# Eight layers of linear attention, gated by experts: where VectorE's routing operations stand in its order

## The chip, the cores and the metric

The kernel runs on the eight cores of one Trainium2 chip. Every core runs the same program on its own input: four cores share a sequence of 1024 tokens, each holds all of it and writes 256 tokens of the result. The cores don't talk to each other. The metric is the device time of the slowest core in microseconds, median of several runs.

Engines in the rows: PE is TensorE (PEld its weight loads), DVE is VectorE, ACT is ScalarE, POOL is GpSimd, SP issues the DMAs.

## What is computed

```python
xn = layernorm(x)                       # 1024 tokens of 128
s = xn
for i in range(8):                      # eight layers
    residual = s
    Q = elu(s @ Wq[i] + bq[i]) + 1      # 16 heads of 64: 8 blocks of 128 columns
    K = elu(s @ Wk[i] + bk[i]) + 1
    V = s @ Wv[i] + bv[i]
    KV, sumK = (K * V).sum(tokens), K.sum(tokens)
    att = Q * KV / (Q * sumK + 1e-6)
    s = norm(gelu(att @ Wo[i] + bo[i]) + residual, ln1[i])
    h = gelu(gelu(s @ W1[i] + b1[i]) @ W2[i] + b2[i])
    s = norm(h + s, ln2[i])
# experts: on the 256 own tokens of xn
p = softmax(xn @ gw + gb)               # 32 experts in 8 groups of 4
keep the 4 groups with the largest sum of their two best, then the 4 best experts
y = sum over experts of weight * (silu(xn @ w1 + b1) * (xn @ w3 + b3)) @ w2 + b2, and a shared expert
out = x + s * silu(y)
```

## The kernel before

**Halves and blocks.** The state is kept transposed (128 features by 1024 tokens) and worked on in two halves of 512 tokens, a and b. A layer has 8 blocks of 128 columns, for each half one product for keys, queries and values. For exact enough products each fp32 operand is split into an upper and a lower part (state_h and state_l, y_h and y_l, wk_h and wk_l and so on), and three products are summed in a bank.

**One layer on the engines.** TensorE multiplies k, q and v into banks. ScalarE takes the exponential of k and q, GpSimd clips and scales the query's (curve_q, line 1107, 128x512), VectorE joins exponential and linear branch (phi_k, line 696; phi_q, line 714) and multiplies and sums keys by values (kv, line 705). When all keys of blocks 4 to 7 are there, VectorE adds their sums and bounds them (sum_k, guard, lines 721 and 724), ScalarE takes the logarithm (ln_c) and then the tanh of all queries, and the output products follow. Then come the norms, for each half and twice a layer: a centred product, ScalarE's square (line 1046), VectorE's split of the square (sq1 and sq2, lines 832 and 836), a product for the variance, ScalarE's logarithm and exponential (1054, 1059), and VectorE's norm (line 865, into mid for the first, state for the second). Of mid VectorE makes upper and lower part (mid_hi, mid_lo: lines 875 and 879), which the up products (1265 to 1269) wait for; of state it makes state_h and state_l (lines 888 and 892), which the next layer's products wait for. VectorE and GpSimd also split the next layer's weights there (905 to 917 on VectorE, 1064 on GpSimd).

**The order.** Each engine works through its own written list of steps (DVE_ORDER for VectorE, ACT_ORDER and so on), once for each layer; a step with a trailing `-` belongs to the layer before. In time it is strictly that list: an engine does nothing out of order, and waits on semaphores where an operand isn't there.

**Choosing the experts.** The generator `routing()` yields 40 small VectorE operations, one at a time, in a chain: each waits through `route` (line 535) for the one before. The first five (logits) come behind the first layer's bias_y. ScalarE then takes the exponential of the logits (prob). The other 35 are put between the steps of VectorE's list. Their names in the rows: tot, prob, hi, lo, first, second, score (sum of the two best of a group), above, equal, keep, drop, masked (groups chosen), best (largest values), more, tie, col, cw (the weights). They are of 128x1 to 128x128 elements. The result cw is read by TensorE (line 1294) in the second layer, behind its output products. Before the change, two of them stand ahead of each step from the first mid norm of half a in the first layer on, until none is left; the last one stands between the square splits of the first layer's second norm.

**Ahead of phi_q and after.** In the second layer VectorE's list begins with phi_k steps and, between them, the second norm of the first layer's half b (sq2_hi_b-, sq2_lo_b-, norm2_b-, state_hi_b-, state_lo_b-).

Of the kernel before, what the change touches and what calls it, by code (L numbers as in the profile page):

```python
# [53 lines left out]

def recurrent_attention_gated_by_experts(nc: bass.Bass, t: dict, out: bass.AP):
    _, TB, D = t["x"].shape
    S = TB * P
    OWN = out.shape[0]
# [15 lines left out]
    with ExitStack() as whole:  # L74
# [69 lines left out]
        with ExitStack() as c:  # L144
# [175 lines left out]
            def parse(step):  # L320
                late = len(step) - len(step.rstrip("-"))
                name = step.rstrip("-")
                half = None
                if name[-2:] in ("_a", "_b"):
                    name, half = name[:-2], "ab".index(name[-1])
                kind, _, block_ = name.partition(":")
                return kind, int(block_) if block_ else None, half, late
# [7 lines left out]
            def steps(cycle, last):  # L335

                for newest in range(LAST):
                    for step in cycle:
                        kind, b, h, late = parse(step)
                        if newest >= late:  # L340
                            yield from numbered(kind, newest - late, h, b)
                for step in last:
                    kind, b, h, late = parse(step)
                    yield from numbered(kind, LAST - late, h, b)
# [46 lines left out]
            for fill in steps(PE_ORDER, PE_LAST):  # L391
                kind, layer, h, b = fill
# [12 lines left out]


            *_, TURN_A, TURN_B = bank_opened_by
            turn_ps = [banks[TURN_A], banks[TURN_B]]
            idle_ps = turn_ps[1]
# [119 lines left out]
            def _(v):  # L529
# [141 lines left out]
                v.wait_ge(opened, n_opened[0])  # L671

                next_of = routing()
                routing_on = logits_next = False
                for at_step, (kind, layer, h, b) in enumerate(steps(DVE_ORDER, DVE_LAST)):
                    if at_step in late_opening:
# [5 lines left out]
                        for _ in range(LOGIT_STEPS):  # L682
                            next(next_of)
                    if routing_on:
                        for _ in range(2):
                            next(next_of, None)
                    logits_next = (kind, layer) == ("bias_y", 0)
                    routing_on = routing_on or (kind, h) == ("norm1", 0)
# [701 lines left out]
```

## Time and profile before

| | |
|---|---|
| median of 3 runs | 582.07 us (581.78 to 582.15) |
| profiled execution | 582.13 us, span of the slowest core 580.1 us (the others 578.2 to 579.0) |
| busy: PE, DVE, ACT, POOL | 550.4, 483.3, 514.2, 282.9 us |
| chain that ended last | ACT 35%, DVE 30%, issue 16%, PE 15%, POOL 3% |
| steps in it | ACT L933 (table loads) 12%, ACT query L1014 10%, DVE phi_k L696 10%, DVE query L714 6% |

The span is the time from the first to the last instruction of a core. Matmuls are pipelined, so TensorE's busy time counts overlaps. The chain that ended last goes back from the last instruction, at each step to what released it. A line of time gives each operation's start and length; where the operation behind it does not depend on it, it starts shortly before the end of the one ahead, so lengths overlap.

### The profile page before, as it was taken

The page shows a single profiled execution, that of the slowest core. Times are in us where ns is not written, and L with a number is a line of the kernel's source. Part 1 is how long each engine was busy: PE and PEld are TensorE (multiplying, and loading weights), DVE is VectorE, ACT ScalarE, POOL GpSimd, SP SyncE. Part 2 cuts the span into 40 slices and gives each one's busy share as a digit, 9 for nine tenths or more (in the row PEclk, how much of TensorE's full clock was granted, in tenths as well). Part 3 has the DMA queues.
Part 4 walks back from the last instruction along what each step waited for, and adds up shares of the span by engine and source line. Part 5 has one row for each costly group of instructions (what it writes and reads, how often), then busy time and mean ns, then how long its engine had stood idle before and what let it go on. Part 6 is the DMA issues. An engine that isn't in the chain of part 4 may idle for free.

```text
span 580.1 us, 7527 instructions; the slowest of 8 cores (578.2 to 580.1 us)
## 1 busy us (share of the span) xinstructions
PE 550.4 (95%) x2022; PEld 365.8 (63%) x2022; DVE 483.3 (83%) x1219; ACT 514.2 (89%) x793; POOL 282.9 (49%) x190
## 2 busy tenths in 40 slices
PE   7899969999999999999999999999999999999995
PEld 7576435774567755577455774567746677466784
DVE  5889696996789977999779996899968999688962
ACT  2699968899999999999999999998999989998685
POOL 2697202993139821498215972159721596213210
PEclk9899998999999999999999999999999999999999
DMA  7017004001050010140102301033000320012000
GB/s 214 19 47 252 20 0 122 25 1 60 7 139 7 1 37 1 34 139 1 37 0 68 107 5 33 1 69 104 7 31 0 70 104 2 0 65 76 2 0 10
DMA packets 15610, 27.79 MB, mean 48 GB/s; under 512 B 2320, under 2 KB 4816, under 8 KB 15312
## 3 DMA queue, kind: packets, MB, share of 16 engines
q1 hardware_dynamic: 15568, 27.31, 16.2%
q8 instruction: 16, 0.26, 0.2%
q14 instruction: 26, 0.21, 0.1%
HBM read 27.14 MB, written 0.16 MB: 47 GB/s over the span
## 4 chain that ended last, share of the span: by engine, by line
ACT 35%; DVE 30%; issue 16%; PE 15%; POOL 3%; ACTq 0%; DVEq 0%; POOLq 0%
ACT L933 12%; ACT query L1014 10%; DVE phi_k L696 10%; DVE query L714 6%; DVE phi_k L705 4%; ACT y L1054 2%; ACT y L1059 2%; ACT query L1001 2%; POOL query L1107 2%; PE bank L1265 2%; PE bank L1152 2%; ACT y L1041 2%; PE bank L1269 2%; PE bank L1158 2%; PE bank L1266 2%
## 5 line engine op out<-in xcount | busy, mean ns | idle before, releaser
L1107 POOL TENSOR_SCALAR query<-query 128x512 int32<-128x512 f32 x112 | 217.2, 1959 | 45.1 <-ACT query L996 45.1
L1198 PE MATMUL bank<-query,wo_scaled 128*128 128x512 f32 (+1 forms) x240 | 105.3, 580 | 0.0
L989 ACT ACTIVATE phi_k<-bank,bias_k_steps 128x512 int32<-128x512 f32 x128 | 87.1, 688 | 14.9 <-PE bank L1158 13.8
L933 ACT ACT_TABLE_LOAD x76 | 97.5, 1283 | 1.3
L696 DVE SCALAR_TENSOR_TENSOR phi_k<-bank,bias_k,phi_k 128x512 f32<-128x512 f32 x128 | 92.2, 742 | 3.8 <-ACT phi_k L989 3.3
L996 ACT ACTIVATE query<-bank,table_f 128x512 f32<-128x512 f32 (+1 forms) x120 | 79.2, 675 | 10.8 <-PE bank L1158 10.5
L714 DVE SCALAR_TENSOR_TENSOR query<-bank,bias_q,query 128x512 f32<-128x512 f32 (+1 forms) x120 | 85.1, 724 | 1.6 <-POOL query L1107 1.5
L705 DVE CUSTOM_DVE_ANT_0 phi_k<-phi_k,bank 128x512 f32<-128x512 f32 x128 | 85.2, 679 | 1.2 <-PE bank L1158 1.0
L1064 POOL TENSOR_TENSOR wv_l<-raw_v,wv_h 128x512 fp32r<-128x512 f32 x16 | 22.7, 1416 | 114.5 <-DVE wv_h L905 113.4
L1014 ACT ACTIVATE query<-query,half_ln_c 128x512 f32<-128x512 f32 (+1 forms) x120 | 74.2, 696 | 0.3 <-DVE half_ln_c L729 0.2
L1198 PEld LDWEIGHTS bank<-query,wo_scaled 128*128 128x128 f32 x240 | 44.7, 190 | 42.0 <-issue 32.1
L1001 ACT ACTIVATE query<-query 128x512 f32<-128x512 f32 (+1 forms) x120 | 69.9, 612 | 0.9 <-DVE query L714 0.9
L1275 PE MATMUL bank<-hidden,ff 128*128 128x512 f32 (+1 forms) x120 | 55.1, 583 | 0.5
L1152 PE MATMUL bank<-state_h,wv_h 128*128 128x512 f32 x128 | 53.3, 416 | 2.2 <-DVE part_kv L705 1.0
L1152 PE MATMUL bank<-state_h,wq_h 128*128 128x512 f32 (+1 forms) x120 | 48.8, 406 | 6.3 <-DVE state_h L888 3.2
L1152 PE MATMUL bank<-state_h,wk_h 128*128 128x512 f32 x128 | 51.9, 406 | 1.4 <-DVE state_h L888 0.5
L1158 PE MATMUL bank<-state_l,wk_h 128*128 128x512 f32 x128 | 50.8, 397 | 0.1
L1158 PE MATMUL bank<-state_l,wv_h 128*128 128x512 f32 x128 | 50.8, 397 | 0.0
L1153 PE MATMUL bank<-state_h,wv_l 128*128 128x512 f32 x128 | 50.8, 397 | 0.0
L1153 PE MATMUL bank<-state_h,wk_l 128*128 128x512 f32 x128 | 50.5, 395 | 0.0
L1037 ACT ACTIVATE hidden<-bank,table_g 128x512 f32<-128x512 f32 (+1 forms) x60 | 40.1, 674 | 10.1 <-PE bank L1269 9.0
L1158 PE MATMUL bank<-state_l,wq_h 128*128 128x512 f32 (+1 forms) x120 | 47.4, 395 | 0.3
(195 smaller groups left out, 989.0 us busy)
## 6 DMA issues: line engine op xcount, KB each, us to landing
raw_k<-in_wqkv SPq DMA_DIRECT2D x16, 256.0 KB, 5.9
raw_q<-in_wqkv SPq DMA_DIRECT2D x16, 256.0 KB, 6.6
raw_v<-in_wqkv SPq DMA_DIRECT2D x16, 256.0 KB, 6.5
wo<-in_wo SPq DMA_DIRECT2D x16, 256.0 KB, 2.9
w<-in_w SPq DMA_DIRECT2D x1, 2176.0 KB, 13.4
up<-in_ff SPq DMA_DIRECT2D x8, 256.0 KB, 5.1
ff<-in_ff SPq DMA_DIRECT2D x8, 256.0 KB, 6.6
spread<-weight_columns SPq DMA_DIRECT2D x10, 192.0 KB, 3.6
```

Of the source, the lines that this page charges most:

```text
L696: v.scalar_tensor_tensor(out=place, in0=bank_of("k", b, h)[:, :], scalar=bias_k1[:, layer, b:b + 1], in1=place.bitcast(I32), op0=ALU.add, ...
L705: v.tensor_tensor_reduce(place[:, :], place[:, :], bank_of("v", b, h)[:, :], 1.0, 0.0, ALU.mult, ALU.add, part_kv[:, h, b:b + 1]).then_inc ...
L714: v.scalar_tensor_tensor(out=place, in0=bank_of("q", b, h)[:, 0:n], scalar=bias_q1[:, layer, b:b + 1], in1=place.bitcast(I32), op0=ALU.add ...
L933: sc.preload_act_table_set(name)
L989: sc.activation(phi_k[u % RING_K][:, :].bitcast(I32), bank_of("k", b, h)[:, :], ACT.Exp, scale=1.0 / K_STEPS, bias=bias_k_steps[:, layer, ...
L1001: sc.activation(query[u % RING_Q][:, 0:n], query[u % RING_Q][:, 0:n], ACT.Ln, bias=Q_FLOOR)\
L1014: sc.activation(query[u % RING_Q][:, 0:n], query[u % RING_Q][:, 0:n], ACT.Tanh, scale=0.5, bias=half_c[:, b:b + 1]).then_inc(tanh_done, 1)
L1107: pool.tensor_scalar(place.bitcast(I32), place, 1.0, Q_STEPS, ALU.min, ALU.mult)\
L1152: pe.matmul(o, w_h[m][g][:, cols], state_h[:, at], start=True, stop=False)
L1153: pe.matmul(o, w_l[m][g][:, cols], state_h[:, at], start=False, stop=False)
L1158: pe.matmul(o, w_h[m][g][:, cols], state_l[:, at], start=False, stop=True).then_inc(ready, 1)
L1198: pe.matmul(bank_of(kind, 0, h)[:, 0:n], wg[:, b, :], query[u % RING_Q][:, 0:n], start=(b == 0), stop=(b == CB - 1)).then_inc(out_done[h], 1)
```

## The change

A table ROUTING_AT says how many routing operations stand ahead of a step, by kind of step and layer. In the first layer (and for first-layer steps that run late, within the second) three stand ahead of the upper part of each square split (sq1_hi, sq2_hi) and ahead of each norm, once the first mid norm is done. From the second layer on one stands ahead of each kv and each phi_q step, and three ahead of its own late square split and norm. A late step is counted by the layer it belongs to. No operation is added, removed or changed, and the other engines' lists are the same.

```diff
--- before.py
+++ after.py
@@ -671,6 +671,7 @@
                 v.wait_ge(opened, n_opened[0])
 
                 next_of = routing()
+                ROUTING_AT = {"sq1_hi": 3, "norm1": 3, "sq2_hi": 3, "norm2": 3}, {"kv": 1, "phi_q": 1, "sq2_hi": 3, "norm2": 3}
                 routing_on = logits_next = False
                 for at_step, (kind, layer, h, b) in enumerate(steps(DVE_ORDER, DVE_LAST)):
                     if at_step in late_opening:
@@ -682,7 +683,7 @@
                         for _ in range(LOGIT_STEPS):
                             next(next_of)
                     if routing_on:
-                        for _ in range(2):
+                        for _ in range(ROUTING_AT[min(layer, 1)].get(kind, 0)):
                             next(next_of, None)
                     logits_next = (kind, layer) == ("bias_y", 0)
                     routing_on = routing_on or (kind, h) == ("norm1", 0)
```

VectorE, first layer, from the first mid norm on. The names: mid is the normed state, y_h and y_l its parts or those of the sum or square, the operations of line 535 are routing. Before:

```order
L865 SCALAR_TENSOR_TENSOR mid<-bank,table_g,y 128x512
L535 TENSOR_REDUCE tot<-prob 128x2
L535 RECIPROCAL tot<-tot 128x2
L875 TENSOR_SCALAR y_h<-mid,table_g 128x512
L535 TENSOR_TENSOR prob<-prob,tot 128x64
L535 TENSOR_TENSOR hi<-prob 128x32
L879 SCALAR_TENSOR_TENSOR y_l<-mid,table_g,y_h 128x512
L535 TENSOR_TENSOR lo<-prob 128x32
L535 TENSOR_TENSOR first<-hi 128x16
L807 SCALAR_TENSOR_TENSOR y<-state,zero,y 128x512
L535 TENSOR_TENSOR second<-hi 128x16
L535 TENSOR_TENSOR lo<-lo 128x16
```

After:

```order
L866 SCALAR_TENSOR_TENSOR mid<-bank,table_g,y 128x512
L876 TENSOR_SCALAR y_h<-mid,table_g 128x512
L880 SCALAR_TENSOR_TENSOR y_l<-mid,table_g,y_h 128x512
L808 SCALAR_TENSOR_TENSOR y<-state,zero,y 128x512
L824 CAST y_h<-y 128x512
L912 TENSOR_SCALAR wq_h<-raw_q 128x512
L828 TENSOR_TENSOR y_l<-y,y_h 128x512
L535 TENSOR_REDUCE tot<-prob 128x2
L535 RECIPROCAL tot<-tot 128x2
L535 TENSOR_TENSOR prob<-prob,tot 128x64
L833 CAST y_h<-y 128x512
L837 TENSOR_TENSOR y_l<-y,y_h 128x512
```

Before, five steps and seven routing operations stand in twelve rows: two ahead of each step behind the mid norm. After, nine steps and three routing operations: the mid's split, the sum of half b and its split follow one another, and `tot` and its two successors stand ahead of the upper part of the square.

VectorE, first layer, around the mid norm of half b (the row `mid<-bank,table_g,y`). Before:

```order
L905 CAST wv_h<-raw_v 128x512
L535 MAX best<-masked 128x8
L535 TENSOR_TENSOR more<-masked,best 128x64
L917 SCALAR_TENSOR_TENSOR wq_l<-raw_q,wq_h 128x512
L535 TENSOR_TENSOR tie<-masked,best 128x2x32
L535 TENSOR_TENSOR cw<-masked,best 128x64
L865 SCALAR_TENSOR_TENSOR mid<-bank,table_g,y 128x512
L535 TENSOR_REDUCE col<-more 128x2
L535 TENSOR_SCALAR col<-col 128x2
L875 TENSOR_SCALAR y_h<-mid,table_g 128x512
```

After:

```order
L906 CAST wv_h<-raw_v 128x512
L918 SCALAR_TENSOR_TENSOR wq_l<-raw_q,wq_h 128x512
L535 TENSOR_TENSOR hi<-prob 128x32
L535 TENSOR_TENSOR lo<-prob 128x32
L535 TENSOR_TENSOR first<-hi 128x16
L866 SCALAR_TENSOR_TENSOR mid<-bank,table_g,y 128x512
L876 TENSOR_SCALAR y_h<-mid,table_g 128x512
L880 SCALAR_TENSOR_TENSOR y_l<-mid,table_g,y_h 128x512
```

The four routing operations ahead of the mid norm in the rows before and the two behind it have left this place; `hi`, `lo` and `first` stand ahead of the norm, in one group behind the split of wq.

VectorE, start of the second layer (query with bias_q is phi_q, the ISA rows are kv; y_h and y_l are the square split of the first layer's second norm, half b). Before:

```order
L696 SCALAR_TENSOR_TENSOR phi_k,part_k<-bank,bias_k,phi_k 128x512 x2
L832 CAST y_h<-y 128x512
L836 TENSOR_TENSOR y_l<-y,y_h 128x512
L714 SCALAR_TENSOR_TENSOR query<-bank,bias_q,query 128x512
L696 SCALAR_TENSOR_TENSOR phi_k,part_k<-bank,bias_k,phi_k 128x512
L705 ISA phi_k,part_kv<-phi_k,bank 128x512
L705 ISA part_kv 128x1
L714 SCALAR_TENSOR_TENSOR query<-bank,bias_q,query 128x512
L696 SCALAR_TENSOR_TENSOR phi_k,part_k<-bank,bias_k,phi_k 128x512
```

After:

```order
L697 SCALAR_TENSOR_TENSOR phi_k,part_k<-bank,bias_k,phi_k 128x512 x2
L535 TENSOR_TENSOR equal<-equal,earlier 128x128
L535 TENSOR_TENSOR above<-above,equal 128x128
L535 TENSOR_REDUCE keep<-above 128x16
L833 CAST y_h<-y 128x512
L837 TENSOR_TENSOR y_l<-y,y_h 128x512
L535 TENSOR_SCALAR keep<-keep 128x16
L715 SCALAR_TENSOR_TENSOR query<-bank,bias_q,query 128x512
L697 SCALAR_TENSOR_TENSOR phi_k,part_k<-bank,bias_k,phi_k 128x512
L535 TENSOR_SCALAR drop<-keep 128x16
L706 ISA phi_k,part_kv<-phi_k,bank 128x512
L706 ISA part_kv 128x1
```

Three routing operations now stand ahead of the square split, and one ahead of phi_q and of kv. In all twenty-three have moved into the second layer: this group of three, another (best, best, more) ahead of the state norm, and seventeen single ones, the last ahead of the kv step of block 6, half a.

## Rows read from the trace of the kernel before

**Rows 1.** Busy by stage: length, PE, PEld, DVE, ACT, POOL busy us (count), clock, DMA

```profile
71.50:99.10 27.60, 21.69 (x64) 11.93 (x64) 21.55 (x62) 20.36 (x26) 3.45 (x3) 0.94 0.18 34
99.10:128.40 29.30, 28.93 (x122) 22.30 (x121) 29.16 (x73) 27.04 (x47) 27.38 (x15) 1.00 0.11 41
148.00:170.40 22.40, 21.21 (x73) 12.85 (x72) 17.41 (x33) 21.11 (x28) 3.80 (x3) 1.00 0.18 37
```

**Rows 2.** All waits of VectorE, 99.1 to 128.4 us: total, times, longest

```profile
DVE phi_k L696 <- ACT phi_k L989: 0.6, 1, 0.6
```

**Rows 3.** VectorE's line of time, second layer's last guard: start, length, operation, idle before

```profile
127.85 0.53 DVE L724 TENSOR_SCALAR guard<-sum_k 128x4 f32<-128x4 f32 x1
```

**Rows 4.** ScalarE's line of time, the logarithm behind that guard

```profile
128.42 0.21 ACT L1008 ACTIVATE ln_c<-guard 128x4 f32<-128x4 f32 x1 [0.17 <-DVE guard L724]
```

**Rows 5.** VectorE's line of time, norms of the first layer

```profile
71.48 0.75 DVE L865 SCALAR_TENSOR_TENSOR mid<-bank,table_g,y 128x512 f32<-128x512 f32 x1 [1.34 <-ACT y L1059]
...
81.47 1.29 DVE L535 TENSOR_TENSOR more<-masked,best 128x64 f32<-128x64 f32 x1
...
83.68 0.74 DVE L865 SCALAR_TENSOR_TENSOR mid<-bank,table_g,y 128x512 f32<-128x512 f32 x1
...
94.52 0.75 DVE L865 SCALAR_TENSOR_TENSOR state<-bank,table_g,y 128x512 f32<-128x512 f32 x1 [2.26 <-ACT y L1059]
...
95.83 0.75 DVE L892 SCALAR_TENSOR_TENSOR state_l<-state,table_g,state_h 128x512 fp32r<-128x512 f32 x1
...
99.10 0.75 DVE L696 SCALAR_TENSOR_TENSOR phi_k<-bank,bias_k,phi_k 128x512 f32<-128x512 f32 x1 [0.64 <-ACT phi_k L989]
```

**Rows 6.** VectorE's line of time, norms of the second layer

```profile
148.00 0.75 DVE L865 SCALAR_TENSOR_TENSOR mid<-bank,table_g,y 128x512 f32<-128x512 f32 x1 [1.20 <-ACT y L1059]
...
153.37 0.43 DVE L832 CAST y_h<-y 128x512 fp32r<-128x512 f32 x1 [1.22 <-ACT y L1046]
...
156.81 0.75 DVE L865 SCALAR_TENSOR_TENSOR mid<-bank,table_g,y 128x512 f32<-128x512 f32 x1 [1.02 <-ACT y L1059]
...
161.80 0.43 DVE L832 CAST y_h<-y 128x512 fp32r<-128x512 f32 x1 [1.11 <-ACT y L1046]
...
165.83 0.75 DVE L865 SCALAR_TENSOR_TENSOR state<-bank,table_g,y 128x512 f32<-128x512 f32 x1 [0.95 <-ACT y L1059]
...
170.42 0.75 DVE L696 SCALAR_TENSOR_TENSOR phi_k<-bank,bias_k,phi_k 128x512 f32<-128x512 f32 x1 [0.25 <-ACT phi_k L989]
```

**Rows 7.** TensorE's line of time, first up products of half b, both layers

```profile
85.25 0.47 PE L1265 MATMUL bank<-y_h,up_h 128*128 128x512 f32 x1 [2.15 <-DVE y_h L875]
...
158.93 0.47 PE L1265 MATMUL bank<-y_h,up_h 128*128 128x512 f32 x1 [0.17 <-ACT y L1041]
...
159.47 0.39 PE L1269 MATMUL bank<-y_l,up_h 128*128 128x512 f32 x1
```

**Rows 8.** Busy time by stage, one microsecond behind that gap

```profile
88.00:89.00 1.00, 1.00 (x2) 0.81 (x3) 0.29 (x2) 0.39 (x2) 0.00 (x0) 0.50 0.00 0
```

**Rows 9.** Busy by stage, routing operations alone (line 535): length, DVE busy us (count), clock

```profile
77.20:81.45 4.25, 2.02 (x9) 1.00 0.00 0
...
82.80:90.10 7.30, 2.81 (x13) 0.81 0.00 0
```

**Rows 10.** GpSimd's line of time, norms of the second layer

```profile
155.28 1.65 POOL L1064 TENSOR_TENSOR wv_l<-raw_v,wv_h 128x512 fp32r<-128x512 f32 x1 [11.19 <-DVE wv_h L905]
```

**Rows 11.** VectorE's line of time, a single routing operation and the next step

```profile
89.78 0.22 DVE L535 TENSOR_TENSOR cw<-cw,prob 128x64 f32<-128x64 f32 x1
89.92 0.68 DVE L836 TENSOR_TENSOR y_l<-y,y_h 128x512 fp32r<-128x512 f32 x1
```

**Rows 12.** GpSimd's line of time, two query curves of the second layer

```profile
107.12 2.09 POOL L1107 TENSOR_SCALAR query<-query 128x512 int32<-128x512 f32 x1
...
127.75 1.92 POOL L1107 TENSOR_SCALAR query<-query 128x512 int32<-128x512 f32 x1 [0.43 <-ACT query L996]
```

**Rows 13.** VectorE's line of time, the state's lower part of half b

```profile
109.28 1.06 DVE L892 SCALAR_TENSOR_TENSOR state_l<-state,table_g,state_h 128x512 fp32r<-128x512 f32 x1
```


## The prediction, made before the changed kernel was run

> **What bounds the kernel now.** I read the busy time by stage first, then the waits of VectorE in its full stage and what ends it, then VectorE's line of time through the norms of the first two layers, side by side.
>
> The 35 small operations that choose the experts now stand in the first layer, two ahead of every VectorE step from the first mid norm on. Two stages have to be kept apart. In the norms (71.5 to 99.1 us) VectorE is busy 21.55 of 27.60 us and TensorE's clock is at 0.94 of full speed [rows 1]; nothing there is saturated, but the work is one chain from engine to engine, so an operation of VectorE costs what it delays the step behind it. In the key and query steps of the second layer (99.1 to 128.4 us) VectorE is busy 29.16 of 29.30 us [rows 1], and its only wait is 0.6 us, at the first phi_k [rows 2]. At its end stands the guard, for which ScalarE's ln_c waits 0.17 us [rows 3, 4] and behind that the tanh steps. So every operation put in there moves the end.
>
> **What the first layer gains.** The second layer runs the same norms with no routing in them, so it is the model. From the start of the first mid norm to the first phi_k the first layer takes 99.10 - 71.48 = 27.62 us [rows 5], the second 170.42 - 148.00 = 22.42 us [rows 6], although it does three shared steps of the experts beside them. Difference 5.20 us. By place: first mid norm to second mid norm 12.20 against 8.81 us (3.39 less), second mid norm to first state norm 10.84 against 9.02 us (1.82 less), and from there 4.58 against 4.59 us [rows 5, 6]. That is where the pairs stand now: in the first stretch the mid and its split, the sum of half b and its squares are each held back by two, and `more` alone took 1.29 us [rows 5].
>
> In the second stretch 2.15 us of idle TensorE (it waited for y_h, up:0_b) were followed by a window at 0.50 of full speed, that is 1.2 GHz [rows 7, 8]. The second layer had no such window (clock 1.00 [rows 1]); there the same product waited 0.17 us, for ScalarE [rows 7]. The 5.20 us hold this window too. In the changed first layer the products of the experts that fill the gap in the second layer are missing, so TensorE still idles there, if for less than the 2.15 us; I take full speed, and keep the other case as a rival.
>
> The twelve operations that stay in the first layer stand in four groups of three:
> - ahead of square split b (tot, reciprocal, prob): VectorE waits there 1.22 us in the model [rows 6]; three chained operations take about 0.72 us (0.22 each, as 4.83 us for 22 [rows 9], and 0.03 between them). Hidden.
> - ahead of mid norm b (hi, lo, first): the model waits 1.02 us [rows 6]. But GpSimd's lower part of wv runs then, 155.28 to 156.93 [rows 10], and an operation with two operands in SBUF waits for it, as `more` did: 1.29 us for a 128x64 operation whose neighbour took 0.22 [rows 5, 11]. So hi starts near 156.8 and the mid norm 0.5 us late, at 157.3. With 1.31 us from a norm to its lower part and 0.75 for that (94.52, 95.83 [rows 5]) y_l is there at 159.4, and the product that reads it starts at 159.47 anyway, since the first of the three waits for ScalarE until 158.93 [rows 7]. Just hidden; if it is not, it costs up to 0.5.
> - ahead of square split a of the second norm (second, lo, second): 1.11 us of wait in the model [rows 6]. Hidden.
> - ahead of the state norm (score, above, equal): 0.95 us of wait [rows 6], 0.8 us of work, behind the lower part of the up weights on GpSimd. Just hidden, at worst 0.2.
>
> Gain: 5.2 us, from 3.8 (the slow window stays, or a group sticks out) to 5.4 (no expert products ahead of the up products).
>
> **What the second layer pays.** Twenty-three operations come into its saturated stage: three ahead of square split b, three ahead of state norm b, seventeen single ones ahead of phi_q and kv steps. Twenty-two of them have 2.02 + 2.81 = 4.83 us of busy time in the first layer [rows 9]; `more`, without its block, is one more of 0.22: 5.05 us. An operation ahead of an independent one lets it start 0.08 us before its own end (89.78 + 0.22 against 89.92 [rows 11]); one ahead of an operation that needs its result adds some 0.03 instead. Nineteen are of the first kind (17 single, 2 last of three), four of the second: 5.05 - 19 x 0.08 + 4 x 0.03 = 3.65 us. Nothing hides it: there is no idle time on VectorE to put it in, and no engine behind it has work that could cover it, since ln_c already waits for the guard. Behind each on VectorE's queue stand the phi_k that frees a bank for TensorE and the phi_q that frees a query for the logarithm; both just shift.
>
> Then there is GpSimd, busy 27.38 of 29.30 us in this stage with the curve of the queries [rows 1], one operation of 1.92 us after another [rows 12]. The state's lower part, which reads two operands from SBUF, took 1.06 us where it started 0.09 us behind the start of such an operation (107.12 + 2.09 = 109.21 is the end of the one before, within 0.02), against 0.75 us in the norms [rows 12, 13, 5]: 0.31 us of wait. The guard, four columns wide, took 0.53 us from 0.10 us behind a start [rows 3, 12]. Both end as if the first 0.46 us or so of GpSimd's operation shut them out. Fifteen such operations in 29.3 us [rows 1] shut 24% of the time, and who falls in waits 0.23 us in the mean: 0.055 each. Sixteen of the twenty-three read two operands from SBUF, three more are short tensor_scalars of the guard's kind, which the guard shows to be stopped too and for which I double it: 16 x 0.055 + 3 x 0.11 = 1.2 us. The two waits that are there now (0.31 and about 0.36) fall anew, some 0.3 less. So 0.9 us; from -0.6 (both old waits gone, no new one) to 3.2 (seven of the nineteen hit near the start of an operation).
>
> The Trainium skill, "SBUF — State Buffer", section "Who interferes with whom", says more than that: the one of the two engines that comes second is blocked until the first has finished its whole instruction. Held against the trace it is right for GpSimd's subtraction and not for its tensor_scalar, which let the state's lower part end at 110.34, before it had ended itself.
>
> **Sum.** -5.20 + 3.65 + 0.9 = -0.65 us. No operation is added or taken away, no DMA moves, and the weights are needed by the transposition only behind the last output product of the second layer. The profiled execution was 582.13 us (span 580.1 and 2.0 around it), 0.06 above the median of 582.07. So 581.4 us.
>
> **The rivals.**
> - Less is paid in the second layer (0.22). The moved operations fall between GpSimd's starts and the two old waits go: 3.65 - 0.6 = 3.05 us against 5.2 to 5.4: -2.2, 579.9 us. For it: the order is fixed, so it is one draw of starts and not a mean. Against it: a quarter of the time is shut.
> - The port decides, and the kernel gets slower (0.15). Seven of the nineteen that can be stopped start close behind a start of the query curve and wait 0.4 us each: 2.8 us and the old waits stay; with 3.65 that is 6.5 against 5.2: +1.3, 583.4 us. It decides from 1.55 us of such waits on; slower than can be told from no change, it is from 2.7. For it: the single operations stand ahead of phi_q steps, and these follow GpSimd's ends; against it: the mean above.
> - TensorE's half speed stays (0.11). It still idles ahead of up:0_b of the first layer, with nothing of the experts to do. The stretch with the window cost 1.82 us more than the model; the pairs of operations ahead of its splits are at least 0.4 of that, so the window is at most 1.4. Gain 3.8: 4.55 - 3.8 = +0.75, 582.8 us. Against it: the gap is shorter, as the product waits for ScalarE and no longer for a held up norm.
> - GpSimd shuts VectorE out for its whole operation (0.02). Sixteen operations with a mean wait of 0.96 us, 93% of the time: +14 us more, 595 us. The state's lower part speaks against it [rows 13]. It is what the rule of the Trainium skill ("SBUF — State Buffer", "Who interferes with whom") comes to, taken at its word.
> - The move does nothing, since the chain runs elsewhere in the first layer (0.02): +4.5, 586.6 us. The second layer's 22.42 us speak against it.
>
> **How the numbers follow.** The case of the sum has 0.48, its own range is 580.4 to 582.6 us. About 0.2% (1.2 us) is what a measurement of this kernel can tell from no change, so faster is below 580.9 and slower above 583.2. Faster: all but a little of the first rival and a fifth of the sum's case, 0.30. Slower: the port's case but for a third, a third of the half speed, the two small ones, and some of the sum's, 0.19. Within: 0.51. The range for 8 in 10 reaches to both first rivals: 579.7 to 583.5 us.
>
> **What would show it.** In the changed profile, first mid norm to first phi_k takes 22.4 us (right: 22.0 to 22.8; 23.8 with the slow window); first phi_k to the guard of the second layer takes 28.75 + 4.5 = 33.3 us, VectorE without idle time, against 28.8 now. Single routing operations of 0.17 to 0.22 us, and some of 0.4 to 0.6 where GpSimd had just started. `more` back at 0.2. hi at 1.2 us or so, ahead of mid norm b. It would be wrong if the second layer's stage grew by much less than 3.65 us (there was slack that the waits do not show), or if the first layer kept more than 24 us.

## The result, and the profile after

| | before | changed |
|---|---|---|
| median | 582.11 us (581.74 to 582.61, 11 runs) | 580.76 us (11 runs; nine are 580.24 to 581.23, their median 580.72, two are 615.87 and 629.68) |
| ratio | | 0.9976, 95% interval 0.9966 to 0.9985 |
| profiled: span of the slowest core | 580.1 us (core 0) | 578.7 us (core 7) |

The changed kernel is faster by 1.35 us, 0.24% by the ratio. 581.4 had been forecast, in a range of 579.7 to 583.5. In some runs several cores show a lower granted clock for part of the time and the run takes 590 us or more; the ratios and the mean spans below leave such runs out.

The page of the changed kernel: the span, busy time by engine, and the rows of VectorE and of TensorE's granted clock over 40 slices of 14.5 us.

```profile
span 578.7 us, 7527 instructions; the slowest of 8 cores (577.8 to 578.7 us)
...
PE 550.2 (95%) x2022; PEld 364.5 (63%) x2022; DVE 484.9 (84%) x1219; ACT 514.7 (89%) x793; POOL 283.1 (49%) x190
...
PEclk9899999999999999999999999999999999999999
```

Busy times are within 1.6 us of before for every engine, since no operation was added or removed. The digit of the clock is below 9 only in the second slice (before, the seventh slice, 87 to 101.5 us, had an 8 as well). Two stages differ. First the norms of the first layer and the key and query steps of the second, busy by stage on the slowest core (columns as in [rows 1]):

```profile
71.47:93.98 22.51, 19.68 (x64) 11.25 (x64) 19.47 (x39) 20.26 (x26) 3.80 (x3) 1.00 0.16 38
93.98:126.97 32.99, 30.75 (x122) 21.75 (x121) 32.70 (x96) 27.50 (x47) 27.14 (x15) 1.00 0.11 39
```

Against 27.60 and 29.30 us in [rows 1]: 5.1 us off the first, 3.7 us onto the second, in which VectorE now has 96 operations instead of 73 and is as full as before (32.70 of 32.99). The layers behind are the same within 0.05 us each (71.55 us for most, 72.12 for one).

VectorE's line of time in the first layer's norms (start, length, operation, idle before), the counterpart of [rows 5]:

```profile
71.48 0.75 DVE L866 SCALAR_TENSOR_TENSOR mid<-bank,table_g,y 128x512 f32<-128x512 f32 x1 [1.34 <-ACT y L1060]
...
79.20 1.26 DVE L535 TENSOR_TENSOR hi<-prob 128x32 f32<-128x32 f32 x1
80.50 0.19 DVE L535 TENSOR_TENSOR lo<-prob 128x32 f32<-128x32 f32 x1
80.72 0.18 DVE L535 TENSOR_TENSOR first<-hi 128x16 f32<-128x16 f32 x1
80.81 0.74 DVE L866 SCALAR_TENSOR_TENSOR mid<-bank,table_g,y 128x512 f32<-128x512 f32 x1
...
89.41 0.75 DVE L866 SCALAR_TENSOR_TENSOR state<-bank,table_g,y 128x512 f32<-128x512 f32 x1
...
93.99 0.75 DVE L697 SCALAR_TENSOR_TENSOR phi_k<-bank,bias_k,phi_k 128x512 f32<-128x512 f32 x1 [0.64 <-ACT phi_k L990]
```

Mid to mid takes 9.33 us (12.20 before), mid to state 8.60 (10.84), state to phi_k 4.58 as ever. `hi` took 1.26 us for 32 columns, where its successor took 0.19. GpSimd's line of time shows why:

```profile
78.76 1.65 POOL L1065 TENSOR_TENSOR wv_l<-raw_v,wv_h 128x512 fp32r<-128x512 f32 x1 [11.34 <-DVE wv_h L906]
```

It ends at 80.41 and `hi` at 80.46. TensorE's line of time at half b's up products, which answers [rows 7]:

```profile
82.42 0.46 PE L1266 MATMUL bank<-y_h,up_h 128*128 128x512 f32 x1 [1.17 <-ACT y L1042]
82.72 0.39 PE L1267 MATMUL bank<-y_h,up_l 128*128 128x512 f32 x1
82.94 0.48 PE L1270 MATMUL bank<-y_l,up_h 128*128 128x512 f32 x1
```

The wait is 1.17 instead of 2.15 us, and no stretch at half clock follows (1.00 over the whole stage, 0.94 before).

VectorE's line of time in the second layer, the rows of the moved operations that did not take their 0.2 us, and the steps beside them:

```profile
96.19 0.57 DVE L833 CAST y_h<-y 128x512 fp32r<-128x512 f32 x1
...
97.41 0.41 DVE L535 TENSOR_SCALAR keep<-keep 128x16 f32<-128x16 f32 x1
97.48 0.74 DVE L715 SCALAR_TENSOR_TENSOR query<-bank,bias_q,query 128x512 f32<-128x512 f32 x1
...
100.96 0.48 DVE L535 TENSOR_TENSOR masked<-masked,drop 128x64 f32<-128x64 f32 x1
...
102.42 0.23 DVE L535 TENSOR_TENSOR more<-masked,best 128x64 f32<-128x64 f32 x1
...
103.22 0.42 DVE L535 TENSOR_TENSOR tie<-masked,best 128x64 f32<-128x64 f32 x1
...
106.82 0.74 DVE L893 SCALAR_TENSOR_TENSOR state_l<-state,table_g,state_h 128x512 fp32r<-128x512 f32 x1
...
110.35 0.29 DVE L535 TENSOR_TENSOR tie<-tie 128x64 f32<-128x64 f32 x1
...
126.40 0.57 DVE L725 TENSOR_SCALAR guard<-sum_k 128x4 f32<-128x4 f32 x1
```

y_h, masked and the two ties are longer than bare, by 0.15, 0.26, 0.22 and 0.08 us: 0.71 in all (`keep` is long as well, but the phi_q behind it started after 0.07 us). GpSimd's line of time at `masked`, its row like those of [rows 12]:

```profile
100.75 1.92 POOL L1108 TENSOR_SCALAR query<-query 128x512 int32<-128x512 f32 x1 [1.07 <-ACT query L997]
```

`masked` started 0.21 us behind its start and ended 1.23 us before its end; `more`, begun 1.67 us behind that start, took only 0.23. In return state_l took 0.74 instead of the 1.06 of [rows 13], and state_h ahead of it 0.47 instead of 0.72: 0.58 off. The first phi_k to the start of the last guard is 32.41 us; 33.3 was forecast.

### The profile page after: what moved, and what is told of

Read it like the earlier page. It is cut to its first block, busy times and chain, and to the rows that moved or that the text cites. A ratio compares the mean times of both kernels' runs of the same rounds, so it can differ in the third digit from the quotient of the medians.

```text
span 578.7 us, 7527 instructions; the slowest of 8 cores (577.8 to 578.7 us)
## 1 busy us (share of the span) xinstructions
PE 550.2 (95%) x2022; PEld 364.5 (63%) x2022; DVE 484.9 (84%) x1219; ACT 514.7 (89%) x793; POOL 283.1 (49%) x190
## 3 DMA queue, kind: packets, MB, share of 16 engines
q1 hardware_dynamic: 15568, 27.31, 16.6%
HBM read 27.14 MB, written 0.16 MB: 47 GB/s over the span
## 4 chain that ended last, share of the span: by engine, by line
ACT 35%; DVE 29%; issue 16%; PE 16%; POOL 3%; ACTq 0%; DVEq 0%; POOLq 0%
ACT L934 12%; DVE phi_k L697 10%; ACT query L1015 9%; DVE query L715 6%; DVE phi_k L706 4%; ACT y L1055 2%; ACT y L1060 2%; ACT query L1002 2%; ACT hidden L1038 2%; PE bank L1266 2%; POOL query L1108 2%; ACT y L1042 2%; PE bank L1270 2%; PE bank L1267 2%; PE bank L1153 2%
## 5 line engine op out<-in xcount | busy, mean ns | idle before, releaser
L1154 PE MATMUL bank<-state_h,wq_l 128*128 128x512 f32 (+1 forms) x120 | 46.7, 390 | 0.0
```

Source lines behind the costliest of these rows:

```text
L1154: pe.matmul(o, w_l[m][g][:, cols], state_h[:, at], start=False, stop=False)
```

## The experiments

In each, the stage means the second layer from its first phi_k to the end of its last guard. The distances named are those of all eight cores and agree within 0.05 us unless said. The kernel before took 582.08 us beside the first four kernels. The code cuts show the lines that matter; what only follows from them is left out.

**The first layer's half alone.** Twelve operations as in the changed kernel, the other 23 left out, so the weights of the experts are the softmax's and not those of the chosen.

```diff
-                            next(next_of, None)
+                            if done_steps[0] < 17:
+                                next(next_of, None)
```

> The changed kernel with its twelve routing operations of the first layer, and without the 23 behind them (the choice of the groups and experts is left out; the transposition takes prob in place of cw). Theory A: VectorE has no idle time in the key and query steps of the second layer, so all that the 23 operations take there (first phi_k to guard 32.4 us in the changed kernel against 28.75 before) is paid by the end: 3.7 us less than the changed kernel's 580.76, so 577.1 us, and first phi_k to guard back at 28.8. Rival B: part of that stage's growth was hidden behind ScalarE or TensorE later on, or comes from elsewhere; then 578.5 us or more, with the stage at 28.8 and another one longer.

Measured: 575.79 us (575.51 to 576.39), ratio 0.9897 (0.9883 to 0.9910). The stage takes 29.30 us instead of 32.98: the 23 cost 3.68 us, all of it on the path. The time fell by more, 4.97 us. One cause was found beside: in the changed kernel (and before) the sixth layer's stage has a gap of VectorE that nothing in the profile releases, and a few blocked operations behind it. VectorE's line of time there, changed kernel:

```profile
408.82 0.17 DVE L725 TENSOR_SCALAR guard<-sum_k 128x4 f32<-128x4 f32 x1
409.25 0.75 DVE L697 SCALAR_TENSOR_TENSOR phi_k<-bank,bias_k,phi_k 128x512 f32<-128x512 f32 x1 [0.26 <-issue]
...
412.65 0.58 DVE L722 TENSOR_TENSOR sum_k<-part_k 128x4 f32<-128x4 f32 x1
```

With 23 instructions fewer this layer takes 71.56 us like the others instead of 72.12, 0.56 less. The remaining 0.7 us are not accounted for by a stage. The mean span of all cores fell from 578.0 to 573.6 us, only 0.2 more than the two causes, so most of the rest is in which core is the slowest: the cores started their first phi_k between 15.0 and 16.6 us, differently in every execution.

**No routing at all** (none of the 35; the same remark on the weights).

```diff
-                        for _ in range(ROUTING_AT[min(layer, 1)].get(kind, 0)):
-                            next(next_of, None)
+                        pass
```

> The changed kernel without all 35 routing operations behind the logits (the transposition takes prob). Theory A: the twelve operations in the first layer are hidden in waits that are there anyway, though hi holds the mid norm of half b back by 0.5 us and score the state norm by 0.1: within 0.3 us of the kernel that keeps only these twelve, about 577.0 us. Rival B: the held norms move the end, then 0.6 to 1.0 us less, about 576.3.

Measured: 576.52 us (576.01 to 577.13), ratio 0.9907 (0.9894 to 0.9919). VectorE's norms without any routing operation:

```profile
71.47 0.75 DVE L865 SCALAR_TENSOR_TENSOR mid<-bank,table_g,y 128x512 f32<-128x512 f32 x1 [1.34 <-ACT y L1059]
80.29 0.75 DVE L865 SCALAR_TENSOR_TENSOR mid<-bank,table_g,y 128x512 f32<-128x512 f32 x1 [1.02 <-ACT y L1059]
89.31 0.75 DVE L865 SCALAR_TENSOR_TENSOR state<-bank,table_g,y 128x512 f32<-128x512 f32 x1 [1.95 <-ACT y L1059]
```

Mid to state of both halves is 8.82 + 9.02 = 17.84 us, against 9.33 + 8.60 = 17.93 with the twelve. So the twelve cost 0.1 us: `hi` holds half b's norm back by 0.5, and this is given back before the state's norm. The time is 0.7 us above that of the kernel with the twelve, where at most 0.3 between the two had been expected. The cause is not the twelve: the gap of VectorE had moved from the sixth layer into the second, which took 71.93 us instead of 71.36 (the stage 29.7 instead of 29.3). The mean spans differ by the same 0.6 us.

**Pairs in the first layer, singles in the second.** Twelve in twos ahead of every step as before, the other 23 as changed (`second_from` is the place of the first step of the second layer).

```diff
-                        for _ in range(ROUTING_AT[min(layer, 1)].get(kind, 0)):
+                        for _ in range(2 if done_steps[0] < 17 and layer == 0 else ROUTING_AT[1].get(kind, 0) if at_step >= second_from[0] else 0):
```

> The changed kernel, but the twelve operations of the first layer stand two ahead of each of the six steps from the first mid norm on, as before; the 23 others stand as in the changed kernel. Theory A (place): the pairs hold back the mid's parts, the sum of half b and its split, so that ScalarE's square of half b comes 1.7 us later, and the end with it, less the 0.1 that the two blocked groups cost: 1.5 us over the changed kernel, 582.3 us. Rival B (number): what counts is how many operations stand in the first layer; then the time is the changed kernel's, 580.8 us, and all of the 5.1 us came from the 23 that left it.

Measured: 582.26 us (lowest 581.64), ratio 1.0004 (0.9995 to 1.0013). Mid to mid is 10.52 us (+1.19), mid to state 9.02 (+0.42); the stage 32.98. Twelve small operations in pairs in the chain's way cost 1.6 us more than ahead of its waits. So the places are 1.6 of the first layer's 5.1 us. The other 3.5 came with the 23 that left it (TensorE's clock was at 1.00 from 80 to 100 us here too, so the half-speed stretch is among them), and the 3.7 us that the 23 cost in the second layer use that up: without the places nothing would have been gained.

**The singles ahead of phi_k and kv** instead of phi_q and kv.

```diff
-                ROUTING_AT = {"sq1_hi": 3, "norm1": 3, "sq2_hi": 3, "norm2": 3}, {"kv": 1, "phi_q": 1, "sq2_hi": 3, "norm2": 3}
+                ROUTING_AT = {"sq1_hi": 3, "norm1": 3, "sq2_hi": 3, "norm2": 3}, {"kv": 1, "phi_k": 1, "sq2_hi": 3, "norm2": 3}
```

> The changed kernel with the single operations of the second layer ahead of kv and phi_k steps instead of kv and phi_q. Theory A: an operation costs its own 0.07 to 0.14 us wherever it stands in the full stage, and only the waits for GpSimd's query curve are drawn anew: 0.7 us of new waits in the changed kernel less 0.6 of old ones that fell away, here between -0.6 and +1.2, so 580.2 to 582.0 us, guess 581.1. Rival B: there is slack ahead of phi_k, where VectorE otherwise waits for ScalarE's exponential, and the single operations are free there: 579 us or less, with first phi_k to guard under 31.5 us.

Measured: 581.22 us (580.71 to 581.59), ratio 0.9985 (0.9977 to 0.9994). The stage takes 33.56 us, 0.58 more than with phi_q, so there was no room ahead of phi_k. VectorE's line of time, core 4, two of the operations that were held there:

```profile
112.07 0.46 DVE L535 TENSOR_TENSOR tie<-tie 128x64 f32<-128x64 f32 x1
...
115.19 0.52 DVE L535 TENSOR_TENSOR cw<-cw,logits 128x64 f32<-128x64 f32 x1
```

Seven small operations were longer than bare, by 1.5 us together, twice the 0.71 of the changed kernel. This one other draw of places moved the stage by half a microsecond.

Of the next kernels only lengths within the first two layers are compared, except where a time is given.

**GpSimd's curve of the second layer as a memset,** which writes the tile and reads nothing (the queries of that layer are wrong by it).

```diff
-                        pool.tensor_scalar(place.bitcast(I32), place, 1.0, Q_STEPS, ALU.min, ALU.mult)\
-                            .then_inc(curve_done[h], 1)
+                        ins = pool.memset(place, 1.0) if layer == 1 else \
+                            pool.tensor_scalar(place.bitcast(I32), place, 1.0, Q_STEPS, ALU.min, ALU.mult)
+                        ins.then_inc(curve_done[h], 1)
```

> The changed kernel, with GpSimd's curve of the query tiles in the second layer replaced by a memset of the same tile, which writes but reads nothing (so the queries of that layer are not those of the reference). Theory A (the small operations that took 0.42 to 0.57 us instead of about 0.2, and part_k and state_l beside them, are shut out of SBUF by GpSimd's 1.9 us curve operation while it starts reading): the long ones fall to 0.2 to 0.3 us, and the stage from the first phi_k of the second layer to its last guard takes 31.9 us or less instead of 32.98; the time is 579.7 us or less. Theory B (the long ones wait for their own producer, an operation just before them on VectorE, whatever GpSimd does): they stay at 0.42 to 0.57 us, the stage takes 32.7 to 33.0 us, and the time is within 0.3 us of the changed kernel's 580.8.

Measured: stage 32.21 us on all cores, 0.77 less, between the two expectations; the operations decide. VectorE's line of time, core 6, and GpSimd's:

```profile
95.14 0.47 DVE L833 CAST y_h<-y 128x512 fp32r<-128x512 f32 x1
...
99.81 0.22 DVE L535 TENSOR_TENSOR masked<-masked,drop 128x64 f32<-128x64 f32 x1
...
101.81 0.21 DVE L535 TENSOR_TENSOR tie<-masked,best 128x64 f32<-128x64 f32 x1
...
124.70 0.46 DVE L725 TENSOR_SCALAR guard<-sum_k 128x4 f32<-128x4 f32 x1
```

```profile
99.58 0.53 POOL L1108 MEMSET query<- 128x512 f32 x1 [3.09 <-ACT query L997]
101.77 0.53 POOL L1108 MEMSET query<- 128x512 f32 x1 [1.67 <-ACT query L997]
124.61 1.10 POOL L1108 MEMSET query<- 128x512 f32 x2 [2.65 <-ACT query L997]
```

0.48 became 0.22 and 0.42 became 0.21 with the order untouched; the third (0.29) became 0.21, y_h fell by 0.10, the guard by 0.1. These five are 0.75 us, the whole difference. So they were shut out by GpSimd's curve and did not wait for their own chain. The memset is also shorter (0.53 us against 1.92), but that is not why `masked` and `tie` went through: both lie wholly inside one. The same section of the Trainium skill that the prediction weighed ("SBUF — State Buffer", "Who interferes with whom") says that VectorE operations with two inputs in SBUF contend with a GpSimd instruction that reads SBUF, and not with one that only writes it; the rows of `masked` and `tie` agree. The guard, which has one input, was still held: it took 0.46 us, where the same operation takes 0.17 in the middle of a curve (at 408.82 above), and ended 0.02 us behind the first of the two memsets in its row. So the guard's wait does not show what holds an operation with two inputs. What was expected too large is how much of this there is.

**The kernel before with TensorE kept busy.** Five products of 128x128 into the bank of half b's first `up` in the first layer, ahead of it. The profile shows each as two instructions.

```diff
+                        if (layer, h, b) == (0, 1, 0):
+                            wait_bank(pe, fill)
+                            for _ in range(5):
+                                pe.matmul(o[:, 0:P], average[:, :], average[:, :], start=True, stop=True)
```

> The kernel before, with five extra 128x128 products of TensorE into the bank of the first `up` of half b in the first layer, ahead of it, where TensorE waits for VectorE's norm. Theory A (the stretch at half the clock, 85 to 90 us, follows from TensorE's idle wait before it, and cost the first layer about 1 us between half b's second norm and the state's norm): the granted clock stays at its upper level there, mid norm of half b to state norm takes about 9.5 us instead of 10.2 to 10.8, and the time is about 581.2 us. Theory B (the clock falls for another reason, or the products at half speed were hidden behind VectorE): the time stays at 582.1 us, and the distance at 10.2 to 10.8.

> The kernel before with the five extra TensorE products in the first layer, once more for a time. Its undisturbed cores took 9.62 us from half b's norm to the state's norm instead of 10.24 to 10.84. Theory A (the half-speed stretch sets the slowest core): the time is 0.7 to 1.2 us below the kernel before, 580.9 to 581.4 us. Theory B (the slowest core is set by other differences): within 0.3 us of the kernel before.

TensorE's line of time at that place, core 0 of the second run:

```profile
84.01 1.38 PE L1264 MATMUL bank<-average 128*128 128x128 f32 x10 [0.92 <-ACT y L1041]
85.28 0.48 PE L1270 MATMUL bank<-y_h,up_h 128*128 128x512 f32 x1
85.60 0.40 PE L1271 MATMUL bank<-y_h,up_l 128*128 128x512 f32 x1
```

The up products start at the same time as in [rows 7], but the clock stays up: 1.00 from 80 to 100 us on all eight cores, where it was 0.91 on all eight before. Mid to state of half b takes 9.62 us on every core in both runs; before it took 10.84 on core 0 and 10.24 to 10.59 on the others. So the half-speed stretch followed from TensorE's idle wait, and cost 0.6 to 1.0 us on seven cores and 1.2 on core 0. The time: 581.28 us beside 582.09 for the kernel before, ratio 0.9993 (0.9984 to 1.0003). The median is where it was expected, the interval takes in no change; the time alone does not show it. The mean span of all eight cores does: 578.2 us over ten runs, beside 579.1 over twelve of the kernel before.

**The changed kernel once more.**

> The changed kernel once more, beside the three others. Both theories: 580.8 us (580.3 to 581.3), second-layer stage 32.98 us. The distance of the second-norms kernel to it is what the places of the 23 cost.

Measured: stage 32.97 to 33.00 us on all cores, as in the first profile.

**The 23 in the second layer's norms.** If they cost 3.7 us only because their stage is full, they should cost nothing in waits such as those of [rows 6].

```diff
+                SECOND_LAYER = {("bias_y", None, None): 3, ("y1_hi", 0, None): 3, ("upper_v", None, 0): 5, ("norm1", 0, None): 4,
+                                ("sq1_hi", 1, None): 4, ("sq2_hi", 0, None): 3, ("norm2", 0, None): 1}
```

TensorE's transposition of the weights moves behind the last `down` of half b, and VectorE's step that copies the result (`weight_columns`) behind the split of half b's second sum. The twelve of the first layer stand as changed.

> All 35 operations are done, the twelve in the first layer as changed; the other 23 no longer stand singly behind key and query steps but in VectorE's waits in the second layer's norms (3 behind the bias of half a, 3 behind the first square split of half a, 5 behind the second v steps, 4 behind half a's first norm, 4 behind half b's first split, 3 behind half a's second split, 1 behind its second norm), and TensorE's transposition of the weights follows the last `down` of half b. Theory A (the 23 cost their own lengths, 3.7 us, only because they stand where VectorE sets the pace, and the waits of the second norms are long enough for them): the stage from the first phi_k of the second layer to the end of its last guard takes 29.3 to 29.7 us instead of 32.98, the norms behind it 19.6 to 19.9, and the time is 580.8 - 3.7 = 577.1 us (576.3 to 577.7). Theory B (the waits look free but work of the norms is ready inside them, or GpSimd's two-input operations shut the small ones out there): the norms of the second layer take 1.5 us or more longer than 19.62, and the time is 578.5 us or above.

> The first version with the 23 in the second layer's norms, once more for a time against the kernel before: stage 29.3 us and norm distance 20.14 us as its undisturbed cores showed, so 2.2 + 1.0 - 3.7 + 0.5 against the changed kernel's 580.8, which is 577.6 us on the traces' segments by Theory A (577.3 to 577.9 without the first layer's share, which is the same in both: 580.8 - 3.7 + 0.5); 576.82 us was its one run with all cores undisturbed. Theory B: 578.5 us or above.

Of the first run one time can be used, 576.82 us; the second gave 577.19 us, ratio 0.9921 (0.9907 to 0.9935). The stage fell to 29.29 us, but the way to half a's norm grew from 19.62 to 20.14. VectorE's line of time there, core 7, and GpSimd's:

```profile
137.56 0.42 DVE L911 CAST wv_h<-raw_v 128x512 fp32r<-128x512 f32 x1
138.30 1.38 DVE L838 CAST y_h<-y 128x512 fp32r<-128x512 f32 x1 [0.32 <-ACT y L1052]
```

```profile
138.12 1.27 POOL L1070 TENSOR_TENSOR wv_l<-raw_v,wv_h 128x512 fp32r<-128x512 f32 x1 [5.65 <-DVE wv_h L911]
```

Five operations ahead of wv_h had put it off by 1.1 us, so GpSimd's wv_l now ran when y_h was due. y_h took 1.38 instead of 0.43 us. The same with those five elsewhere (the cut is against the version above):

```diff
-                SECOND_LAYER = {("bias_y", None, None): 3, ("y1_hi", 0, None): 3, ("upper_v", None, 0): 5, ("norm1", 0, None): 4,
+                SECOND_LAYER = {("bias_y", None, None): 3, ("y1_hi", 0, None): 7, ("norm1", 0, None): 5,
```

> The kernel with the 23 in the second layer's norms, with five of them (masked, best twice, more, tie) taken from behind the second v steps, where the trace showed them delaying wv_h, so that GpSimd's wv_l met y_h of the second square split, which took 1.37 us instead of 0.43; four now stand in VectorE's wait of 1.2 us behind masked and one ahead of half a's norm. Theory A (that meeting was the whole of the 0.52 us by which these norms grew): y_h is back at 0.43 us, guard to half a's norm takes 19.6 us instead of 20.14, the undisturbed cores' spans fall by 0.5 against the first version's 574.5 us to about 574.0, and the time is 576.3 to 576.9 us, 0.990 to 0.991 of the kernel before. Theory B (the eleven or so operations themselves fill the norms): the distance stays at 20.1 us or above and the time is that of the first version.

```profile
137.17 0.42 DVE L911 CAST wv_h<-raw_v 128x512 fp32r<-128x512 f32 x1
139.03 0.43 DVE L838 CAST y_h<-y 128x512 fp32r<-128x512 f32 x1 [1.44 <-ACT y L1052]
...
142.92 0.75 DVE L871 SCALAR_TENSOR_TENSOR mid<-bank,table_g,y 128x512 f32<-128x512 f32 x1
```

(VectorE, core 5.) y_h is back at 0.43 us, the distance to the norm at 19.62. 577.05 us (576.50 to 577.16), ratio 0.9914 (0.9900 to 0.9928), just above the 576.9 expected: the best of all that compute the reference, 3.7 us below the changed kernel and 5.0 below the one before. The mean span of the eight cores fell by the 0.5 us that the lines show (574.8 to 574.3 in the mean of the runs), the medians only by 0.1. The second layer takes 71.35 us, as in the kernel without the 23 (71.36): in these waits they cost nothing.

## Why the prediction was right, and which term was off

The direction was right by its own sum, but this was half as large as the gain measured (0.65 against 1.35 us), and the likeliest single verdict given was "within 0.2%" (0.51, against 0.30 for faster). The measured 580.76 us lies inside the range of the sum's own case, near its lower end. Step by step:

- **The first layer's gain (5.20 us).** Right. On core 0, the one that the sum was made on, the stretch fell from 27.62 to 22.50 us: 5.1. The model, the second layer's norms, held within 0.1 us, both for twelve hidden operations and for the place of their one delay (`hi`).
- **All four groups hidden, `hi` just so.** Right: mid norm b came 0.5 us late, as said, and the sum of both halves was 0.1 us above a kernel with no routing. That the product for the upper part waits for ScalarE [rows 7] is what covers it.
- **TensorE's half speed goes.** Right, and the kernel with the five products gives its size, 0.6 to 1.2 us by core, inside the bound of 1.4. The reason given (the gap gets shorter) fits the row, 1.17 us instead of 2.15.
- **The bare cost of the 23 (3.65 us).** Right. The stage grew by 3.70; less 0.71 of new waits and with the 0.58 of old ones added, that is 3.57.
- **The waits for SBUF (+0.9 us).** This term failed: it was 0.71 - 0.58 = +0.13 us. Its mechanism is shown by the memset, for operations with two inputs in SBUF. Two sizes were off. New waits were put at 1.2 us, from the share of time that GpSimd's starts shut, and for three short tensor_scalars double; four operations waited, for 0.71. And the old waits that fall away were put at 0.3, half of the state's lower part and the guard together; the guard stayed (0.57 us), but both parts of the state came clear, 0.58, of which the upper part's 0.25 was not on the prediction's list. The doubled price of the three tensor_scalars rested on the guard, whose wait is of another kind by the memset; one of the three was long (`keep`), for 0.07 us. A mean over random starts is no good measure of 23 fixed ones, and that it came out low here is luck of the places: the kernel with its singles ahead of phi_k had 1.5 us of new waits, above the 1.2, and a stage 0.58 us longer.

Replacing 0.9 by 0.13 moves the sum from -0.65 to -1.42 us; the slowest cores' spans differ by 580.1 - 578.7 = 1.4.

Two things the sum could not hold. It was made on core 0, which had the longest half-speed stretch; on the other seven the norms fell by 4.5 to 4.9 us, and the net gain is 0.8 to 1.2. The metric follows the slowest core, so it was the right one to take. And most of the gain is the clock's, three quarters or more on each core: the kernel before with its clock held up has 12.20 + 9.62 + 29.29 = 51.11 us in the three stretches, the changed one 9.33 + 8.59 + 32.98 = 50.90. Of moving the operations as such 0.2 us are left. The mean spans of all cores say the same: 579.1 us before, 578.2 with the five products, 578.0 changed.

The rivals: the port case and the whole-block case needed waits of over 1.5 and 14 us and found 0.71. In this stage GpSimd worked 27.14 of 32.99 us, and no small operation was held for more than 0.26. The Trainium skill, "SBUF — State Buffer", section "Who interferes with whom", calls the shared pair of ports an exclusive lock, and says of VectorE's two-port modes that whoever issues first holds it for the whole instruction. The trace agrees for GpSimd's subtraction (`hi` ends 0.05 us after it, y_h in the first version with the 23 in the second norms 0.29 us after it) and disagrees for its tensor_scalar of 1.92 us, which held `masked` for 0.26 us only. "Less is paid" (-2.2) named the right mechanism with too much of it. That the move does nothing is out, as the first stretch fell by 5.1 us on core 0.

## What to carry to other kernels

Put small operations into an engine's waits, in groups ahead of the step that waits, never one by one into a stage where the engine is busy 99% of the time: there they cost their bare length (3.7 us for 23), while in the waits of the first layer's norms twelve cost 0.1 and in those of the second layer's 23 cost nothing. Look also at what a delayed step lets another engine begin: five operations ahead of wv_h put GpSimd's subtraction on top of y_h, for 0.5 us. Before crediting a reordering with a gain, look at the granted clock behind the waits that it shortens: five products in TensorE's idle time gave 0.6 to 1.2 us of the same gain.

## What was not expected of the hardware

- A cast with one operand in SBUF is held too, which the prediction had not counted (it spoke of operations with two): y_h took 1.38 us, to 0.29 us past the end of GpSimd's subtraction (138.12 + 1.27), where it takes 0.43 alone. The section of the Trainium skill just named lists casts among the operations that can take the shared pair of ports, in their two-port form; the row agrees.
- VectorE lost 0.26 us (and the layer 0.56) behind a guard with nothing to wait for. In every kernel with all routing operations this was at one place, 25.5 us into the sixth layer; with 23 instructions fewer it was gone, with 35 fewer it stood 25.5 us into the second. Why is open.
- An operation can be long in the profile and cost little: `keep`, 0.41 us long at 97.41, was followed by phi_q at 97.48, so it cost 0.07. Why it was long is open; the reduction whose result it reads had ended 1.1 us earlier.
